# The out-projection's bias: from products with ones on TensorE to a float32 addition on DVE

### What does this kernel compute?

```python
# x: [8, 4096, 1024] float32, D = 1024, H = 16 heads of 64, E = 8 experts
# layer 0, first half: a gated recurrence
y = layernorm(x)
xp = silu(y @ W_in.T)
alpha, beta = sigmoid(xp @ W_alpha.T + b_alpha), sigmoid(xp @ W_beta.T + b_beta)
v = tanh(xp @ W_v.T + b_v)
h[t] = alpha[t] * h[t-1] + beta[t] * v[t]           # scan over the 4096 tokens
x = x + (h * silu(h)) @ W_out.T
# second half: attention over the heads of one token, then experts
n = layernorm(x)
h = rmsnorm(n, gamma1)
q = h @ Wq + bq;  k, v = split((h @ Wdown + bdown) @ Wup + bup)
att = softmax(einsum('bthd,btgd->bthg', q, k) / 8)
out = einsum('bthg,btgd->bthd', att, v)
u = n + (out @ Wo + bo)                             # bo: [1024], the bias in question
h2 = rmsnorm(u, gamma2)
gate = softmax(h2 @ Wg + bg)
x = x + u + einsum('btd,edf,bte->btf', h2, We, gate)
```

### What was edited?

The product of a row of ones with the bias (split into three bfloat16 parts on rows 0, 32 and 64) is left out, and the eighth product of a block stops the accumulation. The eviction writes `ub` as before; after a drain a second DVE operation adds the bias in float32 from `bob`, an array of 128 equal rows, and that operation signals `v_u`. The bias comes from the host as 128 equal rows and is loaded once, 512 KB, in the first tile. The preparation of the three bfloat16 parts, its memsets, loads and waits go.

```diff
--- before.py
+++ after.py
@@ -55,7 +55,7 @@
     wg_d = dram_in("wg", [128, 64])
     cpf_d = dram_in("cpf", [128, 64])
     cph_d = dram_in("cph", [64, 64])
-    bo_d = dram_in("bo", [1, D])
+    bo_d = dram_in("bo", [128, D])
     bgb_d = dram_in("bgb", [128, 32])
     idb_d = dram_in("idb", [128, 128], BF16)
     qm_d = dram_in("qm", [8, 8192], BF16)
@@ -89,8 +89,7 @@
     wgb = sb("wgb", [128, 64], BF16)
     cpf = sb("cpfs", [128, 64], F32)
     cph = sb("cphs", [64, 64], F32)
-    bo3 = sb("bo3", [96, 1024], BF16)
-    one3 = sb("one3", [96, 128], BF16)
+    bob = sb("bob", [128, D], F32)
     bgb = sb("bgbs", [128, 32], F32)
     idb = sb("idbs", [128, 128], BF16)
     hcar = sb("hcar", [128, 8], F32)
@@ -155,10 +154,6 @@
         for b in range(NB):
             sync.dma_start(out=xs[0][:, b * D:(b + 1) * D],
                            in_=xin[b * 128:(b + 1) * 128, :]).then_inc(s_xb[b], 16)
-        sync.wait_ge(g_set, 1)
-        sync.dma_start(out=R3[0:1, 0:1024], in_=bo_d).then_inc(s_bo, 16)
-        sync.dma_start(out=R3[32:33, 0:1024], in_=bo_d).then_inc(s_bo, 16)
-        sync.dma_start(out=R3[64:65, 0:1024], in_=bo_d).then_inc(s_bo, 16)
 
         def load_m(idx):
             if idx < NMU or idx >= NT * NMU:
@@ -225,6 +220,7 @@
                 sync.dma_start(out=qt[64:72, :], in_=qm_d).then_inc(s_c2, 16)
                 sync.dma_start(out=kt[64:72, :], in_=km_d).then_inc(s_c2, 16)
                 sync.dma_start(out=bgb[:, :], in_=bgb_d).then_inc(s_c2, 16)
+                sync.dma_start(out=bob[:, :], in_=bo_d).then_inc(s_bo, 16)
             ec(t, A_WIN)
             for i in range(6):
                 sync.wait_ge(p_abv, t * 24 + 4 * i + 4)
@@ -295,9 +291,6 @@
                 .broadcast_to((128, 4, 128)), OP.mult).then_inc(g_pn, 1)
 
         ld(0)
-        gp.memset(R3[0:96, 0:1024], 0.0)
-        gp.memset(one3[:, :], 1.0)
-        gp.memset(bo3[:, :], 0.0)
         gp.memset(hcar[:, :], 0.0).then_inc(g_set, 1)
         gp.wait_ge(s_xb[2], 16)
         for h in range(1, 5):
@@ -530,8 +523,6 @@
             ec(t, A_WO)
             w0 = wait_m(m0 + 12)
             w1 = wait_m(m0 + 13)
-            if t == 0:
-                pe.wait_ge(v_set, 2)
             for u in range(8):
                 tb, half = u // 2, u % 2
                 if u == 0:
@@ -539,12 +530,11 @@
                 if u >= 4:
                     pe.wait_ge(v_u, t * 8 + u - 3)
                 for kc in range(NCH):
-                    pe.matmul(bk[u % 4][:, :],
-                              F1[:, kc * 512 + tb * 128:kc * 512 + (tb + 1) * 128],
-                              (w1 if half else w0)[:, kc * 512:(kc + 1) * 512],
-                              start=(kc == 0), stop=False)
-                pe.matmul(bk[u % 4][:, :], one3[:, :], bo3[:, half * 512:(half + 1) * 512],
-                          start=False, stop=True).then_inc(p_wo, 1)
+                    mm = pe.matmul(bk[u % 4][:, :],
+                                   F1[:, kc * 512 + tb * 128:kc * 512 + (tb + 1) * 128],
+                                   (w1 if half else w0)[:, kc * 512:(kc + 1) * 512],
+                                   start=(kc == 0), stop=(kc == NCH - 1))
+                mm.then_inc(p_wo, 1)
             ec(t, A_T3)
             for p in range(4):
                 if p == 0:
@@ -609,8 +599,6 @@
                 if mc < NCH:
                     o = (mc % 2) * 3
                     s.wait_ge(p_abv, t * 24 + mc * 3 + 1)
-                    if t == 0 and mc == 0:
-                        s.wait_ge(v_set, 2)
                     if mc >= 2:
                         s.wait_ge(v_g, t * 8 + mc - 1)
                     s.activation(out=ta[mc % 2], in_=bk[o][:, :], func=AF.Tanh, scale=0.5,
@@ -748,20 +736,6 @@
         ln1_nm(0)
         t1(0)
         v.wait_ge(g_set, 1)
-        v.wait_ge(s_bo, 48)
-        bo_f, bo_h, bo_r = R3[0:96, 0:1024], R3[0:96, 1024:2048], R3[0:96, 2048:3072]
-        bo_b = tm[0:96, 0:1024]
-        for i in range(3):
-            src = bo_f if i == 0 else bo_r
-            v.tensor_copy(bo_b, src)
-            v.drain()
-            v.tensor_copy(bo3[32 * i:32 * i + 1, :], bo_b[32 * i:32 * i + 1, :])
-            v.tensor_copy(bo_h, bo_b)
-            v.drain()
-            v.tensor_tensor(bo_r, src, bo_h, OP.subtract)
-            v.drain()
-        v.tensor_copy(sml[:, 0:1], cpf[:, 0:1]).then_inc(v_set, 1)
-        v.drain()
         for t in range(NT + 1):
             if t == NT:
                 ec(t, NEC)
@@ -874,7 +848,12 @@
                 sl = slice(u * 512, (u + 1) * 512)
                 v.wait_ge(p_wo, t * 8 + u + 1)
                 v.scalar_tensor_tensor(ub[:, sl], x1[:, sl], sml[:, R2 + u // 2:R2 + u // 2 + 1],
-                                       bk[u % 4][:, :], OP.mult, OP.add).then_inc(v_u, 1)
+                                       bk[u % 4][:, :], OP.mult, OP.add)
+                if t == 0 and u == 0:
+                    v.wait_ge(s_bo, 16)
+                v.drain()
+                v.tensor_tensor(ub[:, sl], ub[:, sl], bob[:, (u % 2) * 512:(u % 2 + 1) * 512],
+                                OP.add).then_inc(v_u, 1)
             ec(t, 2)
             v.wait_ge(a_r3, t + 1)
             v.tensor_tensor(sml[:, NB3:NB3 + 4], sml[:, N2:N2 + 4], sml[:, RU:RU + 4],
@@ -977,7 +956,7 @@
         "wup": np.ascontiguousarray(arr("L0_ffn_Wup")),
         "wg": np.ascontiguousarray(arr("L0_ffn_Wg").reshape(8, 128, 8).transpose(1, 0, 2).reshape(128, 64)),
         "cpf": cpf, "cph": cph,
-        "bo": np.ascontiguousarray(arr("L0_ffn_bo").reshape(1, D)),
+        "bo": np.ascontiguousarray(np.broadcast_to(arr("L0_ffn_bo").reshape(1, D), (128, D))),
         "bgb": np.ascontiguousarray(np.broadcast_to(np.tile(arr("L0_ffn_bg"), 4), (128, 32))),
         "idb": np.eye(128, dtype=ml_dtypes.bfloat16),
         "qm": np.tile(qm, (1, 64)).astype(ml_dtypes.bfloat16),
```

### What did one profiled run look like?

How to read it: one execution, slowest core, us unless ns; L and a number is a source line. 1 busy time by engine, 2 the same in 40 slices (tenths; PEclk the granted TensorE clock), 3 DMA queues, 4 the chain that set the end, 5 groups by cost and what they waited for, 6 DMA issues and landing times.

```text
span 2069.7 us, 33009 instructions; the slowest of 8 cores (2058.9 to 2069.7 us)
## 1 busy us (share of the span) xinstructions
PE 1954.5 (94%) x11520; PEld 914.0 (44%) x11520; DVE 1229.8 (59%) x2055; ACT 721.7 (35%) x1905; POOL 223.2 (11%) x225
## 2 busy tenths in 40 slices
PE   4666699999999999999999999999999999999899
PEld 2223344444444444445444444444444444444444
DVE  5447446864577546775468645775467754675544
ACT  2226432533443333542325334433335423342100
POOL 5443100110002100020001100020000200011000
PEclk9876699999999999999999999999999999999999
DMA  8999875665533354334543354333543344433344
GB/s 249 311 315 176 159 196 175 174 173 179 188 113 132 123 204 153 132 123 147 199 143 123 123 185 181 121 125 123 205 162 122 123 153 153 143 102 123 118 147 163
DMA packets 49317, 334.25 MB, mean 161 GB/s; under 512 B 5939, under 2 KB 6067, under 8 KB 14326
## 3 DMA queue, kind: packets, MB, share of 16 engines
q1 hardware_dynamic: 41974, 270.92, 37.6%
q0 software_dynamic: 7184, 61.23, 12.3%
HBM read 317.86 MB, written 48.23 MB: 177 GB/s over the span
## 4 chain that ended last, share of the span: by engine, by line
PE 89%; DMA 5%; DVE 2%; issue 2%; POOL 1%; ACT 1%; DVEq 0%; SPq 0%; ACTq 0%; POOLq 0%
PE bank L359 41%; PE bank L414 14%; PE bank L460 6%; PE bank L542 5%; PE bank L428 5%; PE bank L399 5%; DMA we<-wall 2%; PE bank L489 2%; PE bank L515 2%; PE bank L525 2%; PE bank L476 2%; DMA wscr<-wm 1%; PE bank L512 1%; PE bank L441 1%; PE bank L449 1%
## 5 line engine op out<-in xcount | busy, mean ns | idle before, releaser
L359 PE MATMUL bank<-we,h2T 128*128 128x512 bf16 x4096 | 938.1, 379 | 9.9 <-DVE gat L909 6.5
L712 DVE SCALAR_TENSOR_TENSOR xs<-bank,gat,xs 128x512 f32<-128x512 f32 x512 | 383.9, 750 | 442.3 <-PE bank L359 442.0
L359 PEld LDWEIGHTS bank<-we,h2T 128*128 128x128 bf16 x4096 | 386.8, 98 | 435.8 <-issue 21.0
L414 PE MATMUL bank<-F,wm 128*128 128x512 bf16 x1536 | 339.4, 383 | 20.9 <-POOL wm L278 20.1
L291 POOL TENSOR_TENSOR pb<-pb,sml 128x512 bf16<-128x512 bf16 x128 | 132.9, 1039 | 1440.9 <-DVE sml L841 1440.9
L667 ACT ACTIVATE pb<-bank,sml 128x128 bf16<-128x128 f32 x512 | 181.2, 367 | 217.3 <-DVE sml L833 207.0
L414 PEld LDWEIGHTS bank<-F,wm 128*128 128x128 bf16 x1536 | 151.4, 99 | 207.8 <-issue 31.4
L428 PE MATMUL bank<-wm,F 128*128 128x512 bf16 x512 | 113.7, 384 | 12.0 <-POOL wm L278 12.0
L542 PE MATMUL bank<-wm,F 128*128 128x512 bf16 x512 | 123.2, 384 | 0.7 <-DVE F L870 0.7
L781 DVE SCALAR_TENSOR_TENSOR R<-R 128x512 f32<-128x512 f32 x64 | 49.5, 774 | 122.6 <-ACT R L622 122.6
L460 PE MATMUL bank<-F,wm 128*128 128x512 bf16 x512 | 121.6, 380 | 0.0
(11 more groups left out here) (93 smaller groups left out, 1645.8 us busy)
## 6 DMA issues: line engine op xcount, KB each, us to landing
we<-wscr SPq DMA_DIRECT2D x128, 1024.0 KB, 4.8
wm<-wscr SPq DMA_DIRECT2D x98, 1024.0 KB, 5.9
wscr<-wall POOLq DMA_DIRECT2D x16, 1024.0 KB, 13.0
out<-xs SPq DMA_DIRECT2D x32, 512.0 KB, 4.3
wscr<-wm POOLq DMA_DIRECT2D x14, 1024.0 KB, 25.5
xs<-x SPq DMA_DIRECT2D x7, 2048.0 KB, 10.8
xs<-wall POOLq DMA_DIRECT2D x12, 1024.0 KB, 23.3
we<-wall POOLq DMA_DIRECT2D x10, 1024.0 KB, 23.1
```

The source lines that it names most:

```text
L359: mm = pe.matmul(b[:, :], hT[:, kc * 512 + tb * 128:kc * 512 + (tb + 1) * 128], we[ui % NE][:, kc * 512:(kc + 1) * 512], start=(kc == 0), ...
L414: mm = pe.matmul(bk[(mc % 2) * 3 + j][:, :], w[:, (ci % 4) * 1024 + kc * 128:(ci % 4) * 1024 + (kc + 1) * 128], F2[:, kc * 512:(kc + 1) * ...
L712: v.scalar_tensor_tensor(dst, bk[6 + k % 2][:, :], gat[(t - 1) % 2][:, tb * 8 + e:tb * 8 + e + 1], dst, OP.mult, OP.add).then_inc(v_ec, 1)
```

### What were the times without the change?

| | |
|---|---|
| time, median of 3 runs | 2071.92 us (2069.83 to 2075.27) |
| time of the profiled execution, its span | 2072.49 us, 2069.7 us |
| spans of the eight cores | 2058.9 to 2069.7 us |
| TensorE products busy | 1954.5 us, 94%, 11520 instructions |
| weight loads (beside them) | 914.0 us, 44% |
| DVE busy | 1229.8 us, 59%, 2055 instructions |
| ScalarE busy | 721.7 us, 35% |
| GpSimd busy | 223.2 us, 11% |
| chain that ended last | PE 89%, DMA 5%, DVE 2%, issue 2% |
| GB/s in the first four slices (of 51.7 us) | 249, 311, 315, 176 |

### What happened to the run time?

New time over old: 0.9926, so faster.

The kernel after takes 2059.84 us (median of 4 runs) against 2072.66 us (median of 4 runs of before, measured along with it): 12.8 us less, ratio 0.9926, 95% interval 0.9908 to 0.9944. So the size of the gain is known to a few microseconds only.

A forecast was written before the change was run, and what follows sets the result against it. The prediction took TensorE to bound the kernel where the change acts. Its terms, -13.9 + 0.7 + 0.5 = -12.7 us, took the time from 2071.9 to about 2059 us, range 2055 to 2063 us.

The forecast's parts named there:

- DVE's second operation hides beside TensorE: Out-projection blocks: DVE's eviction, drain and addition take about 1.5 us, fitting TensorE's new pitch of 1.73 us.
- 64 x 0.22: Out-projection: the change removes 64 bias products of 0.22 us, 13.9 us, all on TensorE's path.
- the 0.7 us of the first tile: First tile, behind the last block: eviction, squares and normalised rows come about 0.7 us later, given back once.
- the 0.5 us of the start: Start: net +0.5 us from the larger broadcast bias load against the small DVE bias preparation and memsets that go.
- another float32 operation of the same shape: On DVE: the gate product, 128x512 with both float32 inputs in SBUF, 0.67 us; the addition was expected near it.
- The strongest way to slower: Out-projection: addition takes 1.2 us, DVE lags 0.3 us a block, delayed norm and load stall TensorE, some 2078 us.
- the seven expert blocks of 12.1 us: Other seven tiles: the 7.7 us chain after the last eviction hides under 7 x 1.73 us; 0.7 us more fits.
- the prediction's 1.7 us: Start: broadcast bias adds 0.52 MB to a transfer-bound stage, up to 1.7 us at 311 GB/s.

### Why was the prediction right?

**What it said.** The 64 products leave TensorE's path and are worth 13.9 us; DVE's second operation hides beside TensorE; 0.7 us is given back in the first tile and 0.5 us at the start; about 2059 us. Measured were 2059.84 us against 2072.66 us, ratio 0.9926 (0.9908 to 0.9944).

**How much of the agreement is chance.** The sum had 12.7 us and the medians differ by 12.8 us, but agreement to 0.1 us is luck. Without the longest of the four executions of the kernel after, of 2398.67 us, the median is 2057.98 us, 14.7 us less than before. The interval of the ratio allows 11.6 to 19.1 us. The mean over the eight cores is 2051.6 us in these three executions of after and 2065.1 us in twelve of before, 13.5 us apart. Of the terms, 64 x 0.22 is 14.1 us and not 13.9 us, the 0.7 us of the first tile measured 0.77 us, and the 0.5 us of the start is a difference of two guesses that no run confirmed. The mechanism is shown; the last microseconds of the sum are not.

**The main cause is the removal of the 64 products from an engine that hardly waits there.** A bias product adds 1.95 - 1.73 = 0.22 us to a block, as much as one of the eight that carry the real work, though its contraction uses 96 rows of which three are not zero. With only the products left out (no addition either), and the bias preparation untouched, the kernel took 2054.35 us, ratio 0.991 (0.989 to 0.993). With only the preparation left out it took 2072.10 us, ratio 1.0003 (0.999 to 1.0016). The shortest distance between the out-projections of two tiles fell by the 1.76 us of eight products, from 240.93 to 239.17 us, on nearly every core. The Trainium skill, "TensorE: Matmul & The Clock Gate", section "Why this matters for your kernels", says that a single product with a contraction of 32 takes the same time as one of 128. The trace agrees for 96: such a product adds the same 0.22 us to a block, and its records are 381 ns long where those of the 128-row products beside it are 379 ns.

**The addition is hidden because it fits one block, not because DVE is idle on average.** Taken from another float32 operation of the same shape as 0.67 us, it measured 0.693 us. Eviction, drain and addition take 1.52 us of TensorE's 1.73 us, and DVE's wait for the out-projection fell from 80.3 to 22.6 us over the run. With the addition left out of the kernel after, the kernel took 2057.85 us, ratio 0.9932 (0.9910 to 0.9953), no different within the interval, and the six middle distances changed by 0.3 us in total for 44 us of DVE work. The Trainium skill, "VectorE: DVE Perf Modes", section "The TRN2 errata", gives (N + 151) / 0.96 ns for a float32 addition of two tensors, 691 ns measured at 512 elements; the trace has 693 ns.

**The strongest way to slower was real, only not at this price.** The prediction named an addition of 1.2 us, so long that DVE falls behind by 0.3 us a block and a late norm stalls TensorE by over 2 us a tile. With the addition done twice, DVE needs 2.19 us a block and falls behind by 0.46 us. In each of the last seven tiles TensorE then waits 3.00 us, not for the norm but for the bank of the third expert block behind the out-projection; in the first tile its wait for the norm grows to 12.8 us. The kernel is slower than before, ratio 1.0117 (1.0081 to 1.0153). After the change DVE is idle for 0.21 us a block, about a third of the length of the addition. How far beyond this the cost would begin was not measured: no kernel ran between 1.52 and 2.19 us a block.

**The first tile.** It has no expert blocks to fill TensorE's time while the norm is made, and everything that stands in that chain is paid. The wait of the transposes grew from 7.96 us without the addition to 8.73 us with it: 0.77 us, where the prediction had 0.7. In the other seven tiles the chain, 0.77 us longer, is shorter than the seven expert blocks of 12.1 us over it, and TensorE does not wait for it.

**What stays open.** The prediction's 0.5 us for the start (a broadcast load of 0.5 MB against a lighter preparation) could not be tested: the first out-projection begins between 214 and 225 us on the eight cores of one execution before, and its mean of 218.7 us became 219.5 us after, 217.7 us without the addition and 217.6 us with only the products out. This spread covers the 0.5 us. The load was not tried by itself, but two kernels differ in nothing else than how the bias is brought in, since neither makes the products or the addition. With the old preparation the kernel took 2054.35 us (four executions), with the broadcast load 2057.85 us (six), and leaving out the old preparation alone was worth nothing. So the load may cost more than the prediction's 1.7 us; the intervals of the two ratios overlap (0.989 to 0.993 and 0.991 to 0.9953), and the spans of the two profiled executions are alike in the mean over the cores (2047.9 and 2047.6 us), so this is not shown. Nor is it settled why the distance from tile 0 to tile 1 was 2.2 us longer with the addition than without it: 0.77 us is the chain and 1.2 us are longer waits for expert weights, in one execution of each kernel, and what makes these waits longer is open.

### What carries over to other kernels?

A bias folded into the accumulation as a product costs a full product per block, here 0.22 us for three rows that carry something. Where the matrix engine is the bound, it can be worth paying three times that in another engine, if that engine's work on a block stays below the pitch of the blocks (the time from the start of one to the next). Test this block by block in the timeline, here 1.52 us in 1.73 us, and not by the busy share: at 61% busy DVE had room for one addition, and a second one turned a gain of 0.7% into a loss of 1.2%. Then ask for the places where nothing covers the other engine's chain, here the first tile, since there its whole length is paid.

### What did the runs show that was not expected?

The cost of falling out of the pitch is not spread evenly. In the kernel with the addition done twice, being 0.46 us too slow a block (2.19 against 1.73 us) brought no wait at all inside the eight out-projection blocks, since four banks carried the lag; it arrived at once, as 3.00 us, at the third expert block, whose bank waited for the first eviction behind the eight. The total then grew by more than this stall: each distance between tiles by 3.8 us in the mean over the cores.

The rest is the clock. Behind the stall TensorE is sometimes granted 1.2 GHz in place of 2.4 GHz for 3.4 us. Two tiles of one core of this kernel show it; the first four rows are start, us and work of TensorE, the last two a stretch, its length, the busy us (instructions) of PE, PEld, DVE, ACT and POOL, the granted clock, DMA share and GB/s:

```profile
471.73 3.62 PE L352 MATMUL bank<-we,h2T 128*128 128x512 bf16 x16
478.35 10.48 PE L352 MATMUL bank<-we,h2T 128*128 128x512 bf16 x39 [3.00 <-DVE xs L700]
...
715.75 3.62 PE L352 MATMUL bank<-we,h2T 128*128 128x512 bf16 x16
722.36 8.79 PE L352 MATMUL bank<-we,h2T 128*128 128x512 bf16 x39 [3.00 <-DVE xs L700]
...
478.70:482.10 3.40, 3.40 (x10) 1.22 (x8) 0.67 (x3) 2.90 (x6) 0.00 (x0) 0.51 0.01 2
482.10:485.50 3.40, 3.40 (x17) 1.54 (x16) 1.18 (x3) 2.41 (x3) 0.00 (x0) 1.00 0.21 34
```

The same five expert blocks take 10.48 us behind one stall and 8.79 us behind the other, 1.7 us apart. Of the 48 distances between tiles 1 and 7 on the eight cores, 19 have such a fall of the clock, each 19.7 to 21.7 us behind the start of an out-projection; the 3.00 us of waiting end 20.4 us behind it. These 19 are 244.3 us long in the mean, and the 29 others 242.6 us. In the kernel after the same 48 distances are 239.5 us in the mean and the clock falls in none. So the stall costs 3.1 us in every tile, and the clock 1.7 us more in 19 of 48, 0.7 us in the mean. Why it falls behind some of these equal stalls and not behind others is not shown. An idle time of the bounding engine can thus cost more than its own length.
